# The last MLP of a recommendation tower: its dense part first, its splits in another order, four pair reads issued by GpSimd

### What does this kernel compute?

```python
e = jnp.stack([tbl_0[ids[:, 0]], ..., tbl_25[ids[:, 25]]], axis=1)
combined = jnp.concatenate([dense[:, None, :], e], axis=1)          # 2048 x 27 x 128
inter = jnp.einsum('bfd,bgd->bfg', combined, combined)
z = jnp.concatenate([dense, inter[:, iu, ju]], axis=1)              # 351 pairs
h = jnp.concatenate([z, dense], axis=1)                             # 607 columns
h = jnp.maximum(h @ W_top1 + b_top1, 0.0)                           # 512
h = jnp.maximum(h @ W_top2 + b_top2, 0.0)                           # 256
y = h @ W_top3
```

### Which lines change?

Four things. The dense features of the last chunk are split during the turns of the last tile, into space of a one-hot table that is no longer used, and layer 1 of the last MLP begins with them: groups 0 and 1 ahead of the last tile's gram banks, groups 2 and 3 behind them (groups 0 and 1 now accumulate in the banks of the one-hot look-ups). The split of chunk 6's pairs moves from behind the last gram bank to behind the first one. The splits of chunk 7's three slices are each followed by that slice's products, and layer 3 of chunk 6 stands behind the first slice. The last four of the 15 reads of pairs of chunk 7 are issued by GpSimd and no longer by SP.

```diff
@@ -188,10 +190,14 @@
 
     c = CHUNKS - 1
     plan += spread(turns(2 * c)[:-1], hot_items(c, -LATE_STEPS)) + turns(2 * c)[-1:] + grams(2 * c)
-    plan += turns(2 * c + 1) + grams(2 * c + 1)
-    plan += [("split_high", c - 1), ("split_low", c - 1)] + mlp(c - 1, 1) + mlp(c - 1, 2) + mlp(c - 1, 3)
-    plan += [("last_split", k) for k in slices]
-    plan += [("mlp", c, 1, m, k) for k in slices for m in range(M1)] + mlp(c, 2) + mlp(c, 3)
+    plan += turns(2 * c + 1)[:2] + [("dense_split", c)] + turns(2 * c + 1)[2:]
+
+    plan += [("mlp", c, 1, m, KD) for m in range(M1 // 2)]
+    plan += grams(2 * c + 1)[:1] + [("split_high", c - 1), ("split_low", c - 1)] + grams(2 * c + 1)[1:]
+    plan += [("mlp", c, 1, m, KD) for m in range(M1 // 2, M1)] + mlp(c - 1, 1) + mlp(c - 1, 2)
+    for k in range(KP):
+        plan += [("last_split", k)] + [("mlp", c, 1, m, k) for m in range(M1)] + (mlp(c - 1, 3) if k == 0 else [])
+    plan += mlp(c, 2) + mlp(c, 3)
 
 
     shown_at = {}
@@ -255,6 +261,9 @@
         hidden = sb("hidden", [P, M1 + M2, CHUNK], F32)
         h1, h2 = hidden[:, 0:M1, :], hidden[:, M1:M1 + M2, :]
         y = sb("y", [1, CHUNK], F32)
+
+        last_dense_hi, last_dense_lo = (t[UNITS[0][0]][:].rearrange("p c d -> p (c d)")[:, 0:CHUNK]
+                                        for t in (tab_hi, tab_lo))
 
 
         half_cells = [cells[0:VP, n, :, :].rearrange("p c i -> p (c i)") for n in range(2)]
@@ -305,6 +314,7 @@
         stored = [sem(f"stored{n}") for n in range(2)]
         pairs_up = sem("pairs_up")
         last_up = [sem(f"last_up{k}") for k in range(KP)]
+        pool_up = sem("pool_up")
         x_hi_ready = sem("x_hi_ready")
         dense_hi_ready = sem("dense_hi_ready")
         dense_ready = sem("dense_ready")
@@ -344,8 +354,8 @@
 
         def mlp_bank(c, layer, m):
 
-            if c == CHUNKS - 1 and layer == 1 and m >= 2:
-                return ps_turn[m % 2][:].rearrange("p f b -> p (f b)")[:, 0:CHUNK]
+            if c == CHUNKS - 1 and layer == 1:
+                return ps_hot[m][:, 0, :] if m < 2 else ps_turn[m % 2][:].rearrange("p f b -> p (f b)")[:, 0:CHUNK]
 
             if c >= CHUNKS - 2 and (MLP_GROUPS * c + group_index(layer, m)) % 2:
                 return ps_ids[:, 0, :]
@@ -356,8 +366,9 @@
         def dense_of(t):
             return x[:, slot(t), :, 0].rearrange("d (i s) -> d s i", s=4)
 
-        def dense_to(to, tl):
-            return to[:, KD, tl * P:(tl + 1) * P].rearrange("d (s i) -> d s i", s=4)
+        def dense_to(c, to, last_to, tl):
+            to = to[:, KD, :] if c < CHUNKS - 1 else last_to
+            return to[:, tl * P:(tl + 1) * P].rearrange("d (s i) -> d s i", s=4)
 
         def cells_of(c):
             return scratch[c].rearrange("a b i -> (a b i)")[0:BLOCKS * CELLS * FOURS]
@@ -384,7 +395,7 @@
                 for tl in range(TILES):
                     sp.wait_ge(stored[tl], 64 * (c + 1))
                 of = cells_of(c).rearrange("(k e i) -> e k i", k=BLOCKS, i=FOURS)
-                for k, at, cell, n in lines:
+                for k, at, cell, n in lines if c < CHUNKS - 1 else lines[:-POOL_READS]:
                     sp.dma_start(pairs[at:at + n, k, :].rearrange("r (k i) -> r k i", k=BLOCKS),
                                  of[cell:cell + (n - 1) * (F + 1) + 1:F + 1, :, :]).then_inc(
                                      last_up[k] if c == CHUNKS - 1 else pairs_up, 16)
@@ -466,6 +477,14 @@
                                 rows[:, t % 2, row_slot[f], :], None, tables[f - 1],
                                 bass.IndirectOffsetOnAxis(ap=idx[:, t, f - 1:f], axis=0)).then_inc(gathers[t % 2][q], 16)
 
+            pool.wait_ge(x_ready, CHUNKS - 1)
+            for tl in range(TILES):
+                pool.wait_ge(stored[tl], 64 * CHUNKS)
+            of = cells_of(CHUNKS - 1).rearrange("(k e i) -> e k i", k=BLOCKS, i=FOURS)
+            for k, at, cell, n in lines[-POOL_READS:]:
+                nc.gpsimd.dma_start(pairs[at:at + n, k, :].rearrange("r (k i) -> r k i", k=BLOCKS),
+                                    of[cell:cell + (n - 1) * (F + 1) + 1:F + 1, :, :]).then_inc(pool_up, 16)
+
         @block_.tensor
         def _(pe):
             def turn_group(t, q):
@@ -537,7 +556,7 @@
 
                     if last_chunk and layer == 1:
                         if m < 2:
-                            pe.wait_ge(mlp_out, MLP_GROUPS * c)
+                            pe.wait_ge(look_out, units_to(CHUNKS))
                         else:
                             pe.wait_ge(turn_out, turns_to(NT))
                     elif n <= MLP_GROUPS * (CHUNKS - 2):
@@ -552,8 +571,11 @@
                     elif m == 0 and (k == 0 or last_chunk):
                         pe.wait_ge(x_ready, c + 1 + k)
                     r = slice_rows(k)
-                    for part, (w, of) in enumerate(((w1_hi, x_hi), (w1_hi, x_lo), (w1_lo, x_hi))):
-                        last = nc.tensor.matmul(ps, w[0:r, k, m * P:(m + 1) * P], of[0:r, k, :],
+                    hi, lo = x_hi[0:r, k, :], x_lo[0:r, k, :]
+                    if last_chunk and k == KD:
+                        hi, lo = last_dense_hi, last_dense_lo
+                    for part, (w, of) in enumerate(((w1_hi, hi), (w1_hi, lo), (w1_lo, hi))):
+                        last = nc.tensor.matmul(ps, w[0:r, k, m * P:(m + 1) * P], of,
                                                 start=k == KD and part == 0, stop=k == KP - 1 and part == 2)
                 elif layer == 2:
                     if c == 0 and m == 0 and k == 0:
@@ -655,21 +677,21 @@
                 copy(x_hi[0:KR, 0:KP, :], pairs[0:KR, :, :]).then_inc(x_hi_ready, 1)
 
             def split_dense(c):
-                if c:
+                if c == CHUNKS - 1:
+                    act.wait_ge(hot_used, len(hot_steps))
+                    act.wait_ge(turn_out, turns_to(NT - 1, 1))
+                elif c:
                     act.wait_ge(mlp_ready, MLP_GROUPS * (c - 1) + M1)
                 for tl in range(TILES):
-                    last = copy(dense_to(x_hi, tl), dense_of(TILES * c + tl))
+                    last = copy(dense_to(c, x_hi, last_dense_hi, tl), dense_of(TILES * c + tl))
                 last.then_inc(dense_hi_ready, 1)
 
             def split_slice(k):
-                c = CHUNKS - 1
-                if k == KD:
-                    split_dense(c)
-                    return
-                else:
-                    act.wait_ge(last_up[k], 16 * per_slice)
-                    last = copy(x_hi[0:KR, k, :], pairs[0:KR, k, :])
-                last.then_inc(x_hi_ready, 1)
+                act.wait_ge(mlp_ready, MLP_GROUPS * (CHUNKS - 2) + M1)
+                act.wait_ge(last_up[k], 16 * (per_slice if k < KP - 1 else per_slice - POOL_READS))
+                if k == KP - 1:
+                    act.wait_ge(pool_up, 16 * POOL_READS)
+                copy(x_hi[0:KR, k, :], pairs[0:KR, k, :]).then_inc(x_hi_ready, 1)
 
             def take_mlp(c, layer, m):
                 n = MLP_GROUPS * c + group_index(layer, m)
@@ -757,8 +779,8 @@
             def split_dense(c):
                 dve.wait_ge(dense_hi_ready, c + 1)
                 for tl in range(TILES):
-                    last = nc.vector.tensor_tensor(dense_to(x_lo, tl), dense_of(TILES * c + tl),
-                                                   dense_to(x_hi[:].bitcast(F32), tl), ALU.subtract)
+                    last = nc.vector.tensor_tensor(dense_to(c, x_lo, last_dense_lo, tl), dense_of(TILES * c + tl),
+                                                   dense_to(c, x_hi, last_dense_hi, tl).bitcast(F32), ALU.subtract)
                 last.then_inc(dense_ready, 1)
 
             def split_input(c):
@@ -767,11 +789,7 @@
                                         x_hi[0:KR, 0:KP, :].bitcast(F32), ALU.subtract).then_inc(x_ready, 1)
 
             def split_slice(k):
-                c = CHUNKS - 1
-                if k == KD:
-                    split_dense(c)
-                    return
-                dve.wait_ge(x_hi_ready, c + 1 + k)
+                dve.wait_ge(x_hi_ready, CHUNKS + k)
                 nc.vector.tensor_tensor(x_lo[0:KR, k, :], pairs[0:KR, k, :],
                                         x_hi[0:KR, k, :].bitcast(F32), ALU.subtract).then_inc(x_ready, 1)
 
```

More of the change, by code:

```diff
@@ L160, in build @@
     MLP_GROUPS = M1 + M2 + 1
+    POOL_READS = 4
     IN_GRAM, WITH_TURNS, AHEAD_OF_MLP, IN_MLP = UNIT_STEPS[0] + 1, 10, 7, 14
```

### What did one profiled run look like?

One profiled execution on the slowest core, in us unless ns is written; L12 is line 12 of the kernel. 1 busy time (PEld: TensorE's weight loads), 2 busy tenths in 40 slices (PEclk: granted clock), 3 DMA queues, 4 the chain that ended last, 5 costly groups with the idle time before them and its releaser, 6 DMA issues.

```text
span 392.1 us, 10149 instructions
## 1 busy us (share of the span) xinstructions
PE 350.5 (89%) x4130; PEld 322.3 (82%) x4130; DVE 236.5 (60%) x697; ACT 186.8 (48%) x343; POOL 268.4 (68%) x284
## 2 busy tenths in 40 slices
PE   0588896988999899989999899989999899988877
PEld 0477886988989799889988799889998799887765
DVE  2589699758845596448845596448845596420010
ACT  4545454354435553465435553465435553365333
POOL 6777777777777777777777777777777777770000
PEclk9998998999999999999999999999999999998989
DMA  8992264144113431144113431144112431143200
GB/s 188 248 228 73 64 206 107 54 114 117 54 48 93 105 98 47 55 110 128 50 55 91 105 96 49 54 112 127 48 55 89 106 98 49 55 106 78 66 12 0
DMA packets 43446, 35.66 MB, mean 91 GB/s; under 512 B 32820, under 2 KB 35524, under 8 KB 43400
## 3 DMA queue, kind: packets, MB, share of 16 engines
q1 hardware_dynamic: 34408, 16.76, 17.9%
q0 software_dynamic: 8832, 18.11, 16.2%
q10 hardware_dynamic: 160, 0.14, 0.2%
HBM read 29.00 MB, written 5.98 MB: 89 GB/s over the span
## 4 chain that ended last, share of the span: by engine, by line
PE 68%; POOL 18%; issue 6%; ACT 6%; DMA 1%; DVE 1%; ACTq 0%; POOLq 0%
PE ps_hot L508 26%; POOL rows L465 18%; PE ps_gram L527 12%; PE ps_mlp L556 10%; PE ps_mlp L562 7%; PE ps_turn L480 6%; ACT x L587 3%; PE ps_mlp L566 2%; PE ps_ids L493 2%; PE ps_ids L556 1%; ACT hidden L679 1%; PE ps_ids L562 1%; PE ps_turn L556 1%; DMA rows<-in_tbl,idx 1%; ACT hidden L681 1%
## 5 line engine op out<-in xcount | busy, mean ns | idle before, releaser
L465 POOL DMA_INDIRECT rows<-in_tbl,idx x276 | 267.5, 969 | 84.9 <-issue 81.4
L744 DVE TENSOR_SCALAR_CACHE_REDUCE onehot<-ids_b,row_no 125x512 fp32r<-125x512 f32 (+1 forms) x326 | 209.4, 690 | 77.7 <-PE ps_hot L508 72.4
L508 PE MATMUL ps_hot<-onehot,tab_hi 125*128 125x256 f32 x588 | 168.6, 315 | 18.6 <-DVE onehot L744 18.6
L508 PE MATMUL ps_hot<-onehot,tab_lo 125*128 125x256 f32 x588 | 152.7, 287 | 0.0
L508 PEld LDWEIGHTS ps_hot<-onehot,tab_hi 125*128 125x128 f32 x588 | 114.9, 195 | 28.2 <-DVE onehot L744 10.0
L508 PEld LDWEIGHTS ps_hot<-onehot,tab_lo 125*128 125x128 f32 x588 | 115.6, 197 | 0.3
L587 ACT ACTIVATE x<-ps_turn 128x512 f32<-128x512 f32 (+1 forms) x82 | 54.9, 674 | 32.8 <-PE ps_turn L480 32.0
L527 PE MATMUL ps_gram<-x 128*54 128x54 f32 x2048 | 60.8, 218 | 10.1 <-ACT x L587 8.9
L527 PEld LDWEIGHTS ps_gram<-x 128*54 128x54 f32 x2048 | 56.3, 133 | 15.7 <-ACT x L587 10.8
L587 ACT ACTIVATE cells<-ps_gram 118x432 f32<-118x432 f32 x64 | 34.0, 531 | 46.3 <-PE ps_gram L527 40.6
L480 PE MATMUL ps_turn<-ident,rows 128*128 128x128 f32 x292 | 46.2, 277 | 2.7 <-DMA rows<-in_tbl,idx 1.3
(11 more groups left out here) (61 smaller groups left out, 207.6 us busy)
## 6 DMA issues: line engine op xcount, KB each, us to landing
gram_scratch<-cells SPq DMA_DIRECT2D x64, 91.1 KB
rows<-in_tbl,idx POOLq DMA_INDIRECT x276, 2.5
pairs<-gram_scratch SPq DMA_DIRECT2D x96, 26.0 KB
x<-in_tbl SPq DMA_DIRECT2D x3, 448.0 KB
rows<-in_r_dense_output SPq DMA_DIRECT2D x16, 64.0 KB
w<-in_tbl SPq DMA_DIRECT2D x2, 448.0 KB
hidden<-in_W_top SPq DMA_DIRECT2D x3, 234.0 KB
cells<-in_tbl SPq DMA_DIRECT2D x1, 560.0 KB
```

What stands on the lines that cost most here:

```text
L465: pool.indirect_dma_start(rows[:, t % 2, row_slot[f], :], None, tables[f - 1], bass.IndirectOffsetOnAxis(ap=idx[:, t, f - 1:f], axis=0)).t ...
L508: last = nc.tensor.matmul(ps_hot[unit % 2][:, j, :], tab[0:VP, s, :], onehot[0:VP, n % OH_BUFS, j, :], start=(s == 0 and part == 0 and j = ...
L744: nc.vector.tensor_scalar(onehot[0:VP, n % OH_BUFS, 0:many, :], ids_b[0:VP, unit % IDS_BUFS, 0:many, :], row_no[UNIT_STEPS[u]][0:VP, s:s + ...
```

### How long did it take before?

| what | value |
|---|---|
| time, median of 3 (lowest, highest) | 395.67 us (395.3, 395.87) |
| the profiled execution: time, span | 393.96 us, 392.1 us |
| TensorE matmuls busy (page, part 1) | 350.5 us, 89% of the span |
| ScalarE busy, VectorE busy, GpSimd busy | 186.8 us, 236.5 us, 268.4 us |
| mean granted clock of TensorE | 0.982 |
| chain that ended last (page, part 4) | PE 68%, POOL 18%, issue 6%, ACT 6%, DMA 1%, DVE 1% |

### Faster or slower?

Run time went down by 1.0%.

The changed kernel takes 391.66 us (median; 389.62 to 393.23) beside 395.67 us for the kernel before: a ratio of 0.9900, with a 95% interval of 0.9874 to 0.9925, or about 4.0 us less. The profiled execution took 392.21 us with a span of 389.3 us, at a mean granted clock of 0.991 (before 0.982).

A forecast was written before the change was run, and what follows sets the result against it. The prediction took TensorE's chain behind the last gram banks as setting the end: 3.9 + 0.7 - 2.9 - 0.4, or 1.3 us, plus up to 0.6 us from the clock, about 1.9 us gained; 393.7 us, range 392.3 to 395.0.

The forecast's parts named there:

- the price of the clock: Last layer 1, starting at a granted clock of 0.65: costs about 0.6 us more, regained only if the clock holds.
- a sum of 1.3 us: End of the kernel: 3.9 + 0.7 - 2.9 - 0.4 us, the gain before up to 0.6 us more from the clock.
- Its own row: Profile row of the last layer 1 in the kernel before, cited for its start at a granted clock of 0.65.
- The two old pauses: TensorE's waits behind the gram banks, 1.9 us, and behind layer 3 of chunk 6, 2.0 us; both taken away, 3.9 us.
- The two new ones: TensorE's waits for splits of chunk 7's first and second slices in ScalarE's order: 1.4 and 1.5 us, 2.9 us back.
- The six dense products in the wait ahead of the gram banks: Six dense matmuls put into an existing wait ahead of the gram banks: gain about 0.7 us at full clock.
- The 0.4 us by which the dense split was to delay the gram banks: Dense split among the last evictions of turns: delays the gram banks by some 0.4 us.
- A wait of the gram banks for evictions held up by the moved split: Split between the gram banks holds up their evictions; with low clock behind both new pauses, about 396.8 us; slower 0.07.
- The feared loss: Both new pauses bring the low clock over the matmuls behind them; with held-up gram evictions about 396.8 us; slower 0.07.
- The four reads on GpSimd: Last reads of chunk 7's pairs, issued by GpSimd: should matter little, as the second slice is wanted only later.

### Why was the prediction right and where it failed?

Forecast were 393.7 us (392.3 to 395.0) and a faster kernel; measured were 391.66 us, 4.0 us less than before. The direction held, the size was half of what came, and the measured time lies below the range.

**Main cause.** The gain has two halves. About 1.6 to 2.0 us are waits of TensorE taken off the end of the kernel or filled with its own products, and about 1.9 us are TensorE's clock, which no longer falls to half in the last gram banks and in the last layer 1. The clock's half is shown without taking any wait away. TensorE has three light places at the end: the turns ahead of the last gram banks, the pause behind these banks, and the pause ahead of the last layer 1. With useless products laid into all three, in the kernel before, it took 0.9951 of its time (0.9927 to 0.9974), 1.9 us less, and its trace had the full clock from the last turns to the end. The waits are the rest to the changed kernel's 0.9900, and two traces that both have the full clock there show them: 34.15 us from the last tile's first turn to the last y with the useless products, 32.56 us in the changed kernel.

**The step that failed: the price of the clock.** The prediction allowed for the low clock only in the last layer 1, with "about 0.6 us", and only as something that might come on top of a sum of 1.3 us. Its own row gave more: 3.40 us at a mean clock of 0.65 are about 1.2 us above the full clock, and the low stretch went on behind that row. In the trace of the kernel before, the stretch from the end of layer 2 of chunk 6 to the last layer 1's first eviction takes 9.61 us; with the same waits at the full clock it takes 8.18 us. So that term is 1.43 us. The other low stretch, in the last four gram banks, was in the same profile and was not counted at all: 5.0 us for 128 products that take 3.5 us at the full clock. Together that is 2.9 us in an execution that has both. Over the timed runs it is less: with all three places filled the mean time at half clock fell by 4.1 us (from 13.8 to 9.7), where the two low stretches of the trace hold about 6.9 us, and the time fell by 1.9 us (1.0 to 2.9). That suggests that not every execution of the kernel before has both; the runs are too few to show it.

**The waits: the sum held, by terms that nearly held.** Forecast were 1.3 us, measured 1.6 us in traces at the full clock. The two old pauses, forecast as 1.9 and 2.0 us, were 1.81 and 2.01 us in the trace of the kernel before, and both went. The two new ones, forecast as 1.4 and 1.5 us, came as 1.31 and 1.36 us, for the reason given: ScalarE takes the splits of the last pairs in its order, behind the last eviction of layer 2 and behind y. The six dense products in the wait ahead of the gram banks took 0.70 us, as forecast. The 0.4 us by which the dense split was to delay the gram banks did not come: from the last tile's first turn to the first gram product it is 4.36 us instead of 4.32 us, with six products more inside. A wait of the gram banks for evictions held up by the moved split, which the prediction named as a risk and left out of the sum, did come: 3.86 us instead of 3.5 us. That the sum came so near is in part luck: the last two misses are of one size and cancel.

**The feared loss did not come.** The strongest way to a slower kernel was that each new pause would bring the half clock with it. Behind both, in the one trace, the granted clock reads 1.00.

**The parts.** The earlier split of chunk 6's pairs is the part that carries most: alone, in the kernel before, it takes 392.25 us, 0.9908 of before (0.9878 to 0.9938). At the full clock its pause is worth 1.72 us (11.54 us less 9.82 us from the first gram product to layer 2); the rest fits the mean time at half clock, 12.1 us instead of 15.7 us, though why that fell is not shown. The dense products ahead of the gram banks seem to keep the clock up there: with products in that place all five traces have the banks at the full clock, without them two of three have them at half clock. Moved behind the banks, with all else as changed, the banks took 5.0 us again at a mean granted clock of 0.66; but the timed runs then lost only 0.7 us, with overlapping intervals, so their worth on average is not settled. The new order of the last splits is a loss: with layer 3 of chunk 6 put back ahead of all three splits the kernel took 390.41 us, 0.9875 of before (0.9848 to 0.9902), and the stretch behind layer 2 was 1.38 us shorter in its trace (by the ratios it gains 1.0 us, with intervals that overlap). The four reads on GpSimd are worth nothing, as forecast: with all 15 on SP it took 391.81 us, and the five stretches at the end were equal to 0.01 us.

The Trainium skill, in "Trainium Kernel Development and Optimization", section Key Constraints, says that DMAs issued from several engines run on the same DMA engines, and that spreading them only saves the issuing engine's time. On the issuing time the traces agree: SP needs 4.69 us to issue 11 reads and 6.47 us for all 15, and nothing waits for the difference. That the reads share the same DMA engines, no run here tells.

**What stays open.** Which light place is followed by the half clock in a given execution. The trace of the early split alone has the same light stretch of turns ahead of its gram banks as the kernel before (4.20 and 4.32 us), yet its banks ran at 1.00 where those of the kernel before ran at 0.53 and 0.74. The traces tell where the half clock was in one execution each, and the means how much of it there was; why one light place and not the next, no run tells. The traces put the end 4.61 us shorter and the times 4.0 us (3.0 to 5.0), which allows it; but the device time less the span, which no trace covers, averages 1.9 us in the kernel before and 2.3 us in the changed one, and 1.8 us again with layer 3 of chunk 6 put back ahead of all three splits. Why, no run tells.

### What carries over to other kernels?

When TensorE's work comes in pieces near the end, look up the granted clock of each piece and price a low one as its time less that of the same products elsewhere at the full clock: here 5.0 us against 3.5 us, as much as one of the pauses, which were 1.3 to 2.0 us. Filling a pause can pay twice then, and where only some of several were filled, one trace had the low clock behind the one left empty. One trace tells of one execution: count the low stretches over several before you price them. And when splits and evictions share one in-order engine, a split that is put behind a wait for TensorE makes TensorE wait in turn: group the splits, don't interleave them with what they must wait for.

### What did the runs show of the hardware that was not expected?

- TensorE need not stand still for long to lose its clock. In the kernel before it was busy for 1.91 of the 3.70 us ahead of the last gram banks, with no pause over 0.7 us, and then ran at half clock. All that work was turns; whether other products of the same length would have held the clock, no run tells. In the last layer 1 it fell behind a pause of 2.01 us. The Trainium skill, "TensorE: Matmul & The Clock Gate", section What's actually happening, puts it so: "the default state is throttled, and activity releases the throttle." The traces agree so far as the clock read 0.50 behind light stretches and 1.00 behind the same stretches with products laid in; the trace of the early split alone, with 1.00 behind a light stretch, does not fit so simply.
- Useless products made the kernel faster: 18 of them by 1.6 us, 30 of them by 1.9 us.
- The place of a low stretch is not fixed: in the one trace with two light places filled it came behind the third, and 12 products took 2.56 us there instead of 1.44 us.
- Low stretches early in the kernel, where nothing was changed, vary from execution to execution: two before 110 us in the trace of the kernel before, four in that of the early split alone (an execution of 394.71 us where its others took 391.47 to 392.82 us). The last tile's first turn starts 4.05 us later in the second of these traces (357.43 and 353.38 us). How much of the spread between executions of one kernel, up to 5 us, is theirs is not shown.
- Issuing a read of pairs occupies GpSimd for 0.65 us and SP for 0.40 us (medians in the changed kernel's trace).
